# Expert stage with routing first, and up projections of two token groups at once on the two row halves

## The diff under test

Normalisation is shared by ScalarE and VectorE, two blocks of a group each. All four groups are routed before the latent projections of groups 1 to 3, and the chain that selects the gates runs on VectorE between the splits of the latents. The high and low parts of a latent stand in two tiles, two groups in the two row halves of each. An up projection is three passes of 64 rows, made for two groups at a time, one on each row half; their outputs go to two banks. Banks are dealt out anew: four instead of three for the up projection, two instead of three for the down projection. ScalarE rectifies two steps and then squares them; the last square of each four steps is a multiplication on VectorE.

```diff
-        UG, U1, Y = bank[0:2], bank[2:5], (bank[6], bank[7], bank[5])
-        XT_BANK, LOGITS, LAT_BANK = bank[6:8], bank[5], bank[4]
+        UG, U1, Y = bank[0:2], bank[2:6], bank[6:8]
+        XT_BANKS, LOGITS, LAT_BANKS = (bank[6:8], bank[0:2]), bank[5], bank[2:5]
         LAST_ORDER = (0, 2, 1, 3, 4, 6, 5, 7)
         ROUTER = slice(3 * EW, 3 * EW + E_)
-        EXPERT = lambda s: (s // NG - 1, s % NG)
+
+        on_dve = lambda s: s >= NG and s % 4 == 3
+        dve_squares = lambda s: max(0, (s + 1) // 4 - 1)
+        act_squares = lambda s: max(0, s + 1 - dve_squares(s))
+        pair_done = lambda s: s + 1 if s < NG else NG + (s - NG) // 2 + 1
...
                 def normalise(g):
                     act.wait_ge(neg_mean_ready, 1 if GROUP * g < EARLY else 2)
                     wait(act, x_transposed, g - 1)
-                    for i in range(GROUP):
+                    for i in range(2):
                         b = GROUP * g + i
-                        nc.scalar.activation(xn[:, g % 2, i, :], X[:, b, :], ACT.Identity, bias=neg_mean[:, b:b + 1], scale=rstd[:, b:b + 1]).then_inc(xn_ready, 1)
+                        nc.scalar.activation(xn[:, g % 2, i, :], X[:, b, :], ACT.Identity, bias=neg_mean[:, b:b + 1], scale=rstd[:, b:b + 1]).then_inc(xn_act, 1)
...
                 def round_lat(g):
+                    rows = slice(g % 2 * LAT, (g % 2 + 1) * LAT)
                     act.wait_ge(lat_projected, g + 1)
-                    wait(act, XL_ready, g)
-                    nc.scalar.activation(lat_hi[:], LAT_BANK, ACT.Copy).then_inc(lat_rounded, 1)
-
-                def square_relu(s):
-                    act.wait_ge(gate_ups_done, s + 1)
-                    wait(act, square_done, s - 1)
-                    nc.scalar.activation(relu[:, s % 2, :], UG[s % 2], ACT.Relu).then_inc(relu_done, 1)
+                    nc.scalar.activation(XL_hi[rows, g // 2, :], LAT_BANKS[g % 3][rows, :], ACT.Copy).then_inc(lat_rounded, 1)
+
+                def rectify(s):
+                    act.wait_ge(gate_ups_done, pair_done(s))
+                    wait(act, square_done, act_squares(s - 4))
+                    wait(act, dve_square_done, dve_squares(s - 4))
+                    nc.scalar.activation(relu[:, s % 4, :], UG[s % 2], ACT.Relu).then_inc(relu_done, 1)
+
+                def square(s):
                     act.wait_ge(relu_done, s + 1)
-                    wait(act, hidden_done, s - 1)
-                    nc.scalar.activation(squared[:, s % 2, :], relu[:, s % 2, :], ACT.Square).then_inc(square_done, 1)
+                    wait(act, hidden_done, s - 3)
+                    nc.scalar.activation(squared[:, s % 4, :], relu[:, s % 4, :], ACT.Square).then_inc(square_done, 1)
...
-                for s in range(STEPS):
-                    if s == NG + 3:
+                for s in range(NG):
+                    rectify(s)
+                    square(s)
+                    if s == 2:
                         act.wait_ge(gates_transposed, 1)
-                        nc.scalar.activation(gateT[:].rearrange("p h t -> p (h t)"), LOGITS[:, 0:256], ACT.Copy).then_inc(gateT_ready, 1)
-                    square_relu(s)
-                    e, g = EXPERT(s)
-                    if g == 0 and 0 <= e and e + 1 < E_:
-                        round_expert(e + 1)
+                        nc.scalar.activation(gateT[:].rearrange("p h t -> p (h t)"), Y[1][:, 0:256], ACT.Copy).then_inc(gateT_ready, 1)
+                for n in range(HALVES):
+                    mine = [s for s in (NG + 2 * n, NG + 2 * n + 1) if not on_dve(s)]
+                    for s in (NG + 2 * n, NG + 2 * n + 1):
+                        rectify(s)
+                    for s in mine:
+                        square(s)
+                    if n % 2 == 0 and n // 2 + 1 < E_:
+                        round_expert(n // 2 + 1)
...
+                def normalise(g):
+                    wait(dve, x_transposed, g - 1)
+                    for i in range(2, GROUP):
+                        b = GROUP * g + i
+                        TS(xn[:, g % 2, i, :], X[:, b, :], mean[:, b:b + 1], rstd[:, b:b + 1], ALU.subtract, ALU.mult).then_inc(xn_dve, 1)
...
+                def split_latent(g):
+                    rows = slice(g % 2 * LAT, (g % 2 + 1) * LAT)
                     dve.wait_ge(lat_rounded, g + 1)
-                    STT(XL[:, g, :], lat_hi[:].bitcast(F32), low_rows[:, 0:1], LAT_BANK, ALU.mult, ALU.add).then_inc(XL_ready, 1)
+                    TT(XL_lo[rows, g // 2, :], LAT_BANKS[g % 3][rows, :], XL_hi[rows, g // 2, :].bitcast(F32), ALU.subtract).then_inc(XL_ready, 1)
+
+                def square_here(s):
+                    dve.wait_ge(relu_done, s + 1)
+                    wait(dve, hidden_done, s - 3)
+                    TT(squared[:, s % 4, :], relu[:, s % 4, :], relu[:, s % 4, :], ALU.mult).then_inc(dve_square_done, 1)
...
                 split_XT(0)
+                normalise(2)
                 split_XT(1)
-                mix_latent(0)
+                normalise(3)
                 split_XT(2)
-                mix_latent(1)
                 split_XT(3)
-                mix_latent(2)
-                mix_latent(3)
+                split_latent(0)
 
                 dve.wait_ge(exp_ready, 1)
                 link(TS(gates[:], gates[:], 1.0, None, ALU.add))
                 link(nc.vector.reciprocal(gates[:], gates[:]))
                 link(TT(ranked[:], gates[:], route_bias[:].rearrange("p (a n) -> p a n", a=1).broadcast_to([128, B, E_]), ALU.add))
-                gate_hidden(0)
+                split_latent(1)
                 for b in range(B):
                     ins = nc.vector.max(top[:, b, :], ranked[:, b, :])
                 link(ins)
-                split_expert(0)
-                gate_hidden(1)
+                split_latent(2)
                 for b in range(B):
                     ins = nc.vector.match_replace(cut[:, b, :], top[:, b, :], ranked[:, b, :], -1e30)
                 link(ins)
-                gate_hidden(2)
+                split_latent(3)
                 link(TT(cut[:], cut[:], ranked[:], ALU.not_equal))
                 link(TT(gates[:], gates[:], cut[:], ALU.mult))
                 link(nc.vector.tensor_reduce(gate_sum[:, 0, :], gates[:], AX.X, ALU.add))
-                gate_hidden(3)
+                gate_hidden(0)
                 link(nc.vector.reciprocal(gate_sum[:, 1, :], gate_sum[:, 0, :]))
                 link(TS(gate_sum[:, 1, :], gate_sum[:, 1, :], 2.5, None, ALU.mult))
                 TT(gates_by_expert[:].rearrange("p e g i -> p i g e"), gates[:].rearrange("p (i g) e -> p i g e", g=NG),
                    gate_sum[:, 1, :].rearrange("p (i g a) -> p i g a", g=NG, a=1).broadcast_to([128, GROUP, NG, E_]), ALU.mult).then_inc(gates_ready, 1)
-                for s in range(4, STEPS):
+                split_expert(0)
+                for s in range(1, NG):
                     gate_hidden(s)
-                    e, g = EXPERT(s)
-                    if g == 1 and e + 1 < E_:
-                        split_expert(e + 1)
-                    n = (s - 8) // 2
-                    if s % 2 == 0 and n >= 0:
-                        weigh(n)
...
                 def project_latent(g):
-                    wait(pe, XL_ready, g)
-                    project(LAT_BANK, 0, g).then_inc(lat_projected, 1)
+                    wait(pe, XL_ready, g - 2)
+                    project(LAT_BANKS[g % 3], 0, g).then_inc(lat_projected, 1)
 
                 def up_shared(s):
                     wait(pe, relu_done, s - 1)
                     project(UG[s % 2], 2, s).then_inc(gate_ups_done, 1)
-                    if s == 2:
-                        pe.wait_ge(XL_ready, NG)
-                    wait(pe, hidden_done, s - 2)
-                    project(U1[s % 3], 1, s).then_inc(ups_done, 1)
-
-                def up_expert(s):
-                    e, g = EXPERT(s)
-                    if g == 0:
+                    if s < 3:
+                        pe.wait_ge(XL_ready, (4, 2, 3)[s])
+                    else:
+                        pe.wait_ge(exp_ready, 1)
+                    project(U1[s], 1, s).then_inc(ups_done, 1)
+
+                def up_pair(n):
+                    e, c = n // 2, n % 2
+                    s = NG + 2 * n
+                    if c == 0:
                         pe.wait_ge(we_split, e + 1)
-                    for i, dst, done in ((1, UG[s % 2], gate_ups_done), (0, U1[s % 3], ups_done)):
-                        wait(pe, relu_done, s - 1)
-                        if i == 0:
-                            wait(pe, hidden_done, s - 2)
-                        nc.tensor.matmul(dst, we_hi[:, e % 2, i, :], XL[:, g, :], start=True, stop=False)
-                        nc.tensor.matmul(dst, we_lo[:, e % 2, i, :], XL[:, g, :], start=False, stop=True).then_inc(done, 1)
+                    for i, dst, done in ((1, UG, gate_ups_done), (0, U1[s % 4:s % 4 + 2], ups_done)):
+                        if i == 1:
```

(149 more changed lines are left out.)

17 lines of the change are left out of this document (9 added, 8 removed).

## The program it belongs to

```python
x2 = layernorm(x).reshape(-1, 256)
shared = x2 @ sw1.T * relu(x2 @ swg.T)**2 @ sw2.T
xl = x2 @ Wdown.T                        # 64 latent features
probas = sigmoid(x2 @ Wg.T)
_, idx = top_k(probas + biases, 8)
p = take(probas, idx); p = p / p.sum() * 2.5
w_dense = zeros((T, 16)).at[tokens, idx].add(p)
for e in range(16):
    ye = xl @ rw1[e].T * relu(xl @ rwg[e].T)**2 @ rw2[e].T
    acc = acc + w_dense[:, e:e+1] * ye
x = x + shared + acc @ Wup.T
```

## Baseline

| | |
|---|---|
| time, median of 3 | 1117.4 us |
| time of the profiled execution | 1121.17 us, span 1119.4 us |
| busy over the span | PE 1014.8, PEld 839.5, DVE 776.8, ACT 713.5, POOL 303.9 us |
| busy in 1020 to 1060 us, in the expert steps | PE 39.75, DVE 30.55, ACT 32.78, POOL 16.82 of 40 us, granted clock 1.00 |
| busy in 960 to 976 us, head of the stage | PE 9.63, DVE 5.47, ACT 10.13 of 16 us, granted clock 0.52, 0.50, 0.50, 0.77 by 4 us |
| busy in 988 to 1000 us, shared expert | PE 12.00, DVE 11.31, ACT 6.16 of 12 us, granted clock 1.00 |
| ScalarE, mean of one | ReLU (L2247) 590 ns, square (L2250) 632 ns, rounding of an expert's weights (L2255) 403 ns |
| first and last up projection of an expert on TensorE | start 998.30 and 1099.87 us |

### One profiled run, no edit

One profiled execution on the slowest core, in us unless ns is written; L12 is line 12 of the kernel. 1 busy time (PEld: TensorE's weight loads), 2 busy tenths in 40 slices (PEclk: granted clock), 3 DMA queues, 4 the chain that ended last, 5 costly groups with the idle time before them and its releaser, 6 DMA issues. The chain is left out here.

```text
span 1119.4 us, 19042 instructions
## 1 busy us (share of the span) xinstructions
PE 1014.8 (91%) x6713; PEld 839.5 (75%) x6741; DVE 776.8 (69%) x1533; ACT 713.5 (64%) x1968; POOL 303.9 (27%) x250
## 2 busy tenths in 40 slices
PE   3999999999999999999788966899998799698997
PEld 3888898888989888898677755666775699474555
DVE  4798867667676677666656788788877444366775
ACT  4778866767667776767533357677777244556882
POOL 1343233232323323233201100244444000002442
PEclk9999999999999999999989878799999799799999
DMA  6221000000000010000070000000000000006432
GB/s 207 61 73 57 1 1 1 1 1 1 2 1 1 1 34 1 1 2 1 17 196 1 1 1 1 1 2 2 2 1 1 1 1 1 15 15 141 118 95 76
DMA packets 31837, 31.79 MB, mean 28 GB/s; under 512 B 8192, under 2 KB 23296, under 8 KB 31744
## 3 DMA queue, kind: packets, MB, share of 16 engines
q1 hardware_dynamic: 31744, 30.59, 10.0%
HBM read 28.35 MB, written 2.23 MB: 27 GB/s over the span
## 5 line engine op out<-in xcount | busy, mean ns | idle before, releaser
L329 POOL TENSOR_TENSOR roped_q<-roped_q,sin_q 128x512 f32<-128x512 f32 x64 | 81.9, 1279 | 315.1 <-DVE sin_q L466 315.1
L1575 ACT ACTIVATE win_P<-banks,win_neg_max 128x128 f32<-128x128 f32 x256 | 91.3, 382 | 33.2 <-DVE win_neg_max L1649 32.9
L406 ACT ACTIVATE oT_hi<-banks,bv_col 128x512 fp32r<-128x512 f32 x64 | 44.1, 689 | 87.5 <-PE banks L618 87.5
L329 POOL TENSOR_TENSOR roped_k<-roped_k,sin_k 128x512 f32<-128x512 f32 x64 | 84.1, 1314 | 47.3 <-DVE sin_k L466 47.3
L379 ACT ACTIVATE P<-banks,neg_max 128x128 f32<-128x128 f32 x256 | 90.5, 372 | 7.4 <-DVE neg_max L489 7.4
L1531 POOL TENSOR_TENSOR win_P<-win_P,win_inv 128x512 f32<-128x512 f32 x64 | 66.9, 1045 | 82.5 <-DVE win_inv L1654 82.4
L388 ACT ACTIVATE sin_k<-banks 64x512 f32<-64x512 f32 x128 | 75.9, 593 | 11.6 <-PE banks L37 10.2
L388 ACT ACTIVATE sin_q<-banks 64x512 f32<-64x512 f32 x128 | 76.0, 594 | 8.8 <-PE banks L37 6.6
L492 DVE SCALAR_TENSOR_TENSOR oT_lo<-banks,bv_col,oT_hi 128x512 fp32r<-128x512 f32 x64 | 47.9, 749 | 43.7 <-ACT oT_hi L406 43.2
L597 PE MATMUL banks<-WO_lo,oT_hi 128*128 128x256 f32 x256 | 73.7, 288 | 4.7 <-DVE oT_lo L492 4.7
L618 PE MATMUL banks<-PT,V 128*128 128x128 f32 x512 | 69.0, 278 | 6.6 <-ACT PT L402 6.6
(11 more groups left out here) (386 smaller groups left out, 3207.1 us busy)
## 6 DMA issues: line engine op xcount, KB each, us to landing
moe_gate_of<-moe_gate_rows SPq DMA_DIRECT2D x32, 256.0 KB, 4.1
X<-in_x SPq DMA_DIRECT2D x4, 512.0 KB, 6.7
stage<-in_wqT SPq DMA_DIRECT2D x4, 512.0 KB, 3.9
stage<-in_wvT SPq DMA_DIRECT2D x4, 512.0 KB, 5.6
stage<-in_woT SPq DMA_DIRECT2D x4, 512.0 KB, 4.1
ctx<-in_ctxT SPq DMA_DIRECT2D x4, 512.0 KB, 7.0
out<-X SPq DMA_DIRECT2D x8, 256.0 KB, 2.8
stage<-in_wkT SPq DMA_DIRECT2D x3, 512.0 KB, 3.8
```

Source lines behind the costliest of these rows:

```text
L329: nc.gpsimd.tensor_tensor(roped[w][:, p, :], roped[w][:, p, :], sin_part[w][:], ALU.add).then_inc(roped_sum[w], 1)
L406: nc.scalar.activation(flat(oT_hi[:]), PO[:], ACT.Identity, bias=bv_col[:, (r - 2) % HEADS0:(r - 2) % HEADS0 + 1]).then_inc(oT_hi_ready, 1)
L1575: ins = nc.scalar.activation(P[:, h % 2, s, i, :], SC[2 * (h % 2) + s][:, i * 128:(i + 1) * 128], ACT.Exp, bias=neg_max[:, h % 2, at:at + ...
```

## A guess before measuring

TensorE was taken to bound the expert steps, with VectorE the next limit after the change. From 1117.4 us, 8 us saved in the expert steps and 2.5 us net at the head gave about 1107 us, between 1099 and 1114.

## On the chip

The kernel now needs 0.51% more time.

The changed kernel takes 1123.8 us (median of 6, 1123.23 to 1124.82) against 1117.6 us for the kernel before beside it (median of 6). The ratio is 1.0051, 95% interval 1.0040 to 1.0062: slower, some 6 us. The two profiled executions differ by less, spans of 1123.0 and 1119.4 us, since the one of the kernel before took 1121.2 us, 3.5 us above its median, and that of the changed kernel 1124.8 us, 1.1 us above. What the traces explain is therefore these 3.6 us; where the other 2.5 us lie is not known.

A forecast was written before the change was run, and what follows sets the result against it.

The forecast's parts named there:

- The row halves give half a microsecond for two steps: Expert steps: twelve 64-row passes cost as six, about 1.5 us, so TensorE needs about 2.55 us for two steps.
- Half a square on VectorE costs 0.3 to 0.5 us for two steps: Expert steps: a square on VectorE estimated at 0.6 to 1.0 us, half of it counted in VectorE's load for two steps.
- 2.8 us for two steps, as the buffers even out part of VectorE's load: Expert steps: VectorE is the next limit, 2.8 us for two steps instead of 3.06, saving 8 us over 32.
- VectorE's wait of 3.5 us for the transfer of the gates goes: Head: routing first makes the gates earlier against the experts, so most of VectorE's 3.5 us wait goes.
- The head gains 1 us by shared normalisation and loses 2 us to the split of the last latent: Head: shared normalisation takes out about 1 us; the first shared up projection waits for the last latent's split, costing 2 us.
- The rival that was named: VectorE's stretched square and split stall TensorE, 3.15 us per pair, plus 3 us at the head: 1122 us; slower's chance 0.06.

## Afterwards

### Why the prediction was wrong

The forecast was 1107 us, faster by 10 us; measured were 1123.8 us against 1117.6 us, ratio 1.0051 (1.0040 to 1.0062). **The main cause is that VectorE's new square starts 0.06 us behind an add of GpSimd and stands until that add is over: 1.75 us instead of 0.69 us, 14 times. The split of the next expert's weights stands behind it, and TensorE waits 1.6 us for that split in every four steps.** With the add cut to 16 columns the square took 0.70 us and the kernel 1110.2 us (ratio 0.9909 to the kernel before); with only the order on VectorE changed, so that square and split come before the weighing that starts the add, it took 0.69 us and the kernel 1111.9 us (0.9917). In the changed kernel itself the two squares that come before GpSimd's first add take 0.69 us each.

The trace of the kernel before already held the sign of it, in the split of expert weights, which reads two SBUF tensors too. It takes 0.41 us by itself, but the last 12 of 16 start 0.70 us behind an add and take 0.88 us:

```profile
1043.32 1.29 POOL L2223 TENSOR_TENSOR moe_acc<-moe_acc,moe_weighted 128x512 f32<-128x512 f32 x1 [1.78 <-DVE moe_weighted L2338]
...
1044.01 0.88 DVE L2329 TENSOR_TENSOR moe_we_lo<-moe_we_in,moe_we_hi 128x256 fp32r<-128x256 f32 x1
```

The split ends 0.28 us after that add, the square of twice the columns 0.54 us after its add.

- **The row halves give half a microsecond for two steps: right.** The forecast read from the matmuls at the stage's end that twelve passes of 64 rows cost as six. They start in six pairs 0.23 us apart, the second 0.33 us after the first. TensorE was forecast at 2.55 us for two steps; with all squares on ScalarE two steps took 5.19 / 2 = 2.60 us with TensorE busy 54.54 of 55 us, and the kernel 1100.7 us. Before, two steps took 3.06 us. The Trainium skill's page "TensorEngine Tiling (Array Packing)", section Key Properties, has it that different tiles can execute matmuls in parallel; the trace agrees, with 0.23 us for a pair as for a single one.
- **Half a square on VectorE costs 0.3 to 0.5 us for two steps: the step that failed.** The square was estimated at 0.6 to 1.0 us; it measured 1.75 us in the expert steps, 0.88 us for two of them. It is no stretch by a part but a full stop that lasts to the end of the add: the add kept its 1.27 us, and the square ended 0.54 us after it. The Trainium skill's page "SBUF — State Buffer", section "Who interferes with whom", says that a VectorE instruction with two SBUF inputs contends with a GpSimd instruction that reads SBUF, and that "Issue order, not op shape, decides who blocks". By that rule the trace agrees on both: a square 0.06 us behind the add took 1.75 us, and one 0.16 us ahead of it 0.68 us, with the add at 1.67 us in place of 1.28.
- **2.8 us for two steps, as the buffers even out part of VectorE's load: wrong, 6.87 / 2 = 3.43 us.** The forecast had VectorE's load set this pace, but VectorE was busy for 67.7 of the 80 us from 1020 to 1100 and TensorE for 60.8: neither was full. The order set the pace: TensorE waited for the split, the split for the square, and the square for the add. Of the 1.68 us that four steps lose against the 5.19 us reached, 1.05 us went when the adds were cut. The other 0.63 us is order: TensorE needs the split for the next two steps at once, and the square stands ahead of it. With the split moved ahead, and the square thereby also ahead of the add, the kernel took 1102.1 us (0.9835); with the square then made to wait for the add, 1113.9 us (0.9935) and 6.19 us for four steps. With the hold, 1.00 us of the loss was there although the split was out of the way, so the long square costs by itself too. The prediction counted VectorE's load but not who waits at which place in its queue.
- **VectorE's wait of 3.5 us for the transfer of the gates goes: right, and it was worth more.** It has no line after. Before, TensorE stood 2.47 us for it and its granted clock was 0.50 for some 3 us more; the first twelve expert steps, in which this lay, took 23.1 us before and 18.2 us after.
- **The head gains 1 us by shared normalisation and loses 2 us to the split of the last latent: the sum came out by luck.** The head was 1.07 us longer, as forecast, but both terms were too small. The wait for that split was 3.73 us, and TensorE then ran 2.5 us at a granted clock of 0.50. With the split moved ahead of the search pass of the gate selection the wait fell to 1.44 us, the clock stayed at 1.00, and the head was 3.7 us shorter, which is 2.6 us less than before the change: so the rest of the head gained 2.6 us or more.
- **The rival that was named came close in time, 1122 us, with half of its mechanism.** It had VectorE's square and split stretch to over 1.2 us each, TensorE wait for VectorE at every pair of steps because of two down banks, 3.15 us per pair, and a stall of 3 us at the head. The long square and the stall came about; the split took 0.41 us, since the square before it had waited the add out, and a pair took 3.43 us. TensorE did not wait for the down banks: from 1010 to 1100 us it waits for the split, at every second pair.

The sum as measured, from the two traces: head +1.1 us; expert steps +3.8 us, of which the first three groups of four steps -4.9 us and the next twelve +8.8 us, as each took 6.87 us in place of 6.14, and the last one -0.1 us; the end -1.0 us; ahead of the stage -0.2 us.

### What to carry to other kernels

Before an operation goes to VectorE, look at where its operands lie and what GpSimd does at that moment: with both operands in SBUF it can stand for the whole of a GpSimd operation on SBUF, as the square did. Here GpSimd's add was released by the weighing and the square stood right behind the weighing in VectorE's queue, so the two met in each of the 14 groups in which there was an add. Put such operations ahead of the one that starts GpSimd, and what TensorE waits for ahead of everything else in the queue. And when a change relieves the bounding engine, work out the others' queues in order of time, not by sums of durations.

### What the runs showed that I had not expected

The race between the two engines is decided by less than 0.2 us, and it is not even: when the add was first the square went from 0.69 to 1.75 us, when the square was first the add went from 1.28 to 1.67 us. The one that comes second stands for what is left of the first, and the add is the longer. Moving the split ahead of the weighing was meant to leave the collision alone and turned it round, because the square, no longer held up by the ReLU, started 0.16 us before the add rather than 0.06 us behind it. In that same kernel one square of 16 still started 0.07 us behind an add, and took 1.76 us.

An idle time of 3.73 us in TensorE was followed by 2.5 us at 1.2 GHz, one of 1.44 us at the same place by none. The wait was 2.3 us shorter and the head 3.7 us, so the first cost more than its own length.
